# A four-layer graph network on eight cores: steps of one node tile, a centred projection, an f16 spread of reciprocals, and the third layer rectified in its bank

### Which function is being tuned?

```python
def layer0(h):                      # graph attention, then a GIN block
    h = einsum('bmi,ih->bmh', h, Wp) + bp
    scores = leaky(h @ a_src [:, :, None] + h @ a_dst [:, None, :], 0.2)
    scores = where(A <= 0, fill, scores)
    h_gat = relu(layernorm(einsum('bmn,bnh->bmh', softmax(scores) * A, h), gat_g, gat_b))
    h_gin = (1 + eps) * h_gat + A @ h_gat
    z = relu(layernorm(h_gin @ W1 + b1, mlp_g, mlp_b))
    return relu(z @ W2 + b2 + h_gat)
def layer1(h):                      # edge attention from an ordinal of each edge
    att = softmax(where(adj > 0, e[cumsum order], NEG), axis=1)
    return diag(att) * (h @ W[0]) + offdiag(att) @ (h @ W[1]) + bias
def layer2(h):                      # Chebyshev terms of L = I - D^-1/2 A D^-1/2
    return relu(h @ W0 + (L @ h) @ W1 + ((2 L L - I) @ h) @ W2 + bias)
def layer3(h):                      # attention over pairs of nodes
    g = h @ others_weight
    att = softmax(where(adj > 0, leaky(u1[idx1] + u2[idx2], 0.1), NEG), axis=1)
    return att @ g + h @ self_weight
for layer in (layer0, layer1, layer2, layer3):
    x = x + layer(relu(layernorm(x)))
```

### Which lines change?

- The second half of layer 2 (`l2_scale`): ScalarE writes the scaled and rectified result back into the PSUM bank instead of into `y["n"]`, and VectorE adds it to x from the bank.
- The steps that looped over four node tiles are split into one step for each tile, so that ORDER can place them one by one.
- The projection weights and their bias are multiplied by a centring matrix on TensorE (`centre`), from the transposed weights that are loaded already, so each projected row has mean zero. `heads_gain` no longer subtracts a mean: one instruction for all four tiles in place of four. One 128x128 matrix less is loaded.
- `recip_row` spreads the reciprocals of the degrees by eight f16 matmuls (high and low part) in place of four f32 ones, and comes behind `root_row`.
- In layer 3 the negated maximum is computed directly, and the step `pair_share` is folded into `pair_shares`.
- The ORDER lists of all engines but SyncE are rearranged.

```diff
--- before.py
+++ after.py
-WPT, L3OT, WP, WZ, WO2, L1A, L1B, L2A, L2B, L2C, L3O, L3S = range(12)
-FIRST_MATRICES = 3
-ROWS, COLUMNS, BIASES, MATRICES = 4, 8, 5, 12
+WPT, L3OT, WZ, WO2, L1A, L1B, L2A, L2B, L2C, L3O, L3S = range(11)
+FIRST_MATRICES = 2
+ROWS, COLUMNS, BIASES, MATRICES = 4, 8, 5, 11
...
+COUNT_TILES, DEGREE_TILES, EDGE_TILES, MASK_TILES, SCORE_TILES, EXP_TILES, WEIGH_TILES, HEAD_TILES = (
+    tuple(f"{name}_{t}" for t in range(4))
+    for name in ("counts", "degrees", "edges", "gat_mask", "scores", "exp", "weigh", "heads"))
...
-        s_root.0 s_root.1 x_apply.0 x_apply.1 x_turn.0 counts x_turn.1 scores.0 adj_high0 project.0
-        exp.0 scores.1 project.1 exp.1 adj_high1 heads_root.0 degrees edge_exp gat_out.0 recip_row
-        degree_root heads_root.1 gin.0 deg_row gat_out.1 root_row f_root.0 gin.1 edge_high mlp_apply.0
...
+        s_root.0 s_root.1 x_apply.0 x_apply.1 x_turn.0 counts_0 counts_1 counts_2 counts_3 scores_0.0
+        x_turn.1 scores_1.0 project.0 scores_2.0 degrees_0 scores_3.0 exp_0.0 exp_1.0 exp_2.0 adj_high0
+        exp_3.0 degrees_1 scores_0.1 scores_1.1 project.1 exp_0.1 exp_1.1 adj_high1 scores_2.1 exp_2.1
+        scores_3.1 exp_3.1 degrees_2 heads_root.0 degrees_3 edge_exp gat_out.0 degree_root heads_root.1
+        gin.0 deg_row gat_out.1 root_row f_root.0 gin.1 recip_row edge_high mlp_apply.0 att_0 mlp_turn.0
...
-        x_stats.0 own_share x_join.0 x_stats.1 own_eye x_join.1 s_root.0 score_weights x_shift.0
-        s_root.1 x_apply.0 x_shift.1 own_eye_low x_apply.1 pair_weights edges biases score_src.0
-        bias_low gat_mask count16 scores.0 row_starts column_counts negmax.0 row_ends pick late_0
-        negmax2.0 late_1 scores.1 score_src.1 weigh.0 recip.0 negmax.1 pick_ends negmax2.1 edge_args
-        late_2 edge_max recip2.0 late_4 heads_stats.0 edge_max2 heads_join.0 edge_negmax heads_var.0
-        weigh.1 heads_gain.0 heads_root.0 degree_recip heads_shift.0 heads_stats.1 recip.1 degree_high
-        heads_join.1 recip2.1 ordinal heads_gain.1 heads_var.1 degrees edge_sum degree_low degree_roots
-        heads_root.1 root_high late_rows root_low heads_shift.1 cap edge_sum2 late_share number
...
+        x_stats.0 own_share x_join.0 x_stats.1 s_root.0 x_join.1 x_apply.0 x_shift.0 score_weights
+        s_root.1 own_eye x_shift.1 centre x_apply.1 edges_0 edges_1 gat_mask_0 gat_mask_1 edges_2 biases
+        edges_3 scores_0.0 score_src.0 bias_low scores_1.0 gat_mask_2 gat_mask_3 count16 scores_2.0
+        scores_3.0 scores_0.1 negmax.0 row_starts negmax2.0 row_ends scores_1.1 pick scores_2.1
+        score_src.1 pick_ends late_0 weigh_0.0 scores_3.1 weigh_1.0 weigh_2.0 negmax.1 edge_args
+        negmax2.1 late_1 recip.0 late_2 edge_max late_4 recip2.0 weigh_3.0 edge_max2 column_counts
+        edge_negmax weigh_0.1 pair_weights heads_stats.0 weigh_1.1 heads_join.0 weigh_2.1 heads_var.0
+        heads_gain.0 weigh_3.1 heads_root.0 recip.1 heads_shift.0 edge_sum recip2.1 late_rows
+        own_eye_low degree_high ordinal edge_sum2 heads_stats.1 heads_gain.1 heads_join.1 degree_low
+        heads_var.1 degrees degree_recip cap heads_root.1 degree_roots heads_shift.1 recip_high
+        root_high recip_low root_low number edge_recip mlp_stats.0 edge_recip2 late_share mlp_join.0
...
-        l1_join.1 own.0 m_root.1 l1_shift.1 l1_apply.1 l1_out.0 l2_stats.0 l1_low.1 l2_join.0 own.1
-        n_root.0 l2_shift.0 l2_apply.0 l2_low.0 l1_out.1 l2_stats.1 lap.0 l2_join.1 n_root.1 u_low.0
...
-        l2_shift.1 late_none l2_apply.1 l2_low.1 l2_out_a.0 l3_stats_a.0 l2_out_b.0 l3_stats_b.0 lap.1
-        l3_join.0 pair_masks p_root.0 u_low.1 l3_apply.0 l3_shift.0 column_none late_mask l2_out_a.1
...
+        l2_low.0 l2_stats.1 l2_join.1 pair_masks lap.0 column_none late_mask n_root.1 l2_shift.1
+        l2_apply.1 u_low.0 l2_low.1 l2_out_b.0 lap.1 l2_out_a.0 l3_stats_a.0 l3_stats_b.0 l3_join.0
+        p_root.0 u_low.1 l3_shift.0 l3_apply.0 l2_out_a.1 l3_stats_a.1 l2_out_b.1 l3_stats_b.1 l3_join.1
...
-        fill_0 score_weights warm_up pair_weights x_turn.0 fill_1 x_turn.1 score_cols.0 score_rows.0
-        fill_late_0 fill_late_1 fill_2 edge_starts project.0 fill_3 score_rows.1 project.1 fill_late_2
-        score_cols.1 fill_late_3 weigh.0 heads.0 picked weigh.1 heads.1 recip_row gin.0 deg_row root_row
-        mlp_in.0 gin.1 edge_turn mlp_base.0 mlp_in.1 att_0 mlp_turn.0 att_1 mlp_out.0 att_2 mlp_base.1
...
+        fill_0 score_weights fill_1 centre warm_up x_turn.0 score_rows.0 score_cols.0 fill_2 fill_3
+        x_turn.1 project.0 score_rows.1 edge_starts score_cols.1 fill_late_0 fill_late_1 fill_late_2
+        fill_late_3 weigh_0.0 weigh_1.0 weigh_2.0 pair_weights project.1 weigh_3.0 heads_0.0 heads_1.0
+        heads_2.0 weigh_0.1 heads_3.0 weigh_1.1 weigh_2.1 picked weigh_3.1 heads_0.1 heads_1.1 heads_2.1
+        heads_3.1 gin.0 deg_row mlp_in.0 root_row gin.1 recip_row edge_turn mlp_base.0 mlp_in.1 att_0
...
+            pool.memset(most[:], 1.0 - 1.0 / P).then_inc(S["pool_chain"], 1)
...
+            pool.affine_select(out=centre[:], in_=most[:], pattern=[[-1, P]], compare_op=ALU.is_equal,
+                               fill=-1.0 / P, base=0, channel_multiplier=1)
...
+                elif name in DEGREE_TILES:
+                    t = tile_of(name)
+                    act.wait_ge(S[f"adj_n{t}_loaded"], 16)
+                    act.activation(scratch[:, t], adj_n[:, t], ACT.Copy,
+                                   accum_out=small[:, K_DEG, t:t + 1]).then_inc(S["deg_made"], 1)
...
+                elif name == "recip_row":
+                    act.wait_ge(S["row_spread"], ROW_COUNT[name])
+                    act.activation(recip_row[:], bank_c[1][:], ACT.Copy, scale=1.0 / SPLIT).then_inc(S["row_made"], 1)
+                elif name in ("deg_row", "root_row"):
+
+                    to, b = {"deg_row": (deg_row, bank_b[1]), "root_row": (root_rows, bank_c[1])}[name]
+                    act.wait_ge(S["row_spread"], ROW_COUNT[name])
+                    act.activation(to[:], b[:], ACT.Copy).then_inc(S["row_made"], 1)
...
-                        ins = act.activation(y["n"][:, q, t], b[q][:, t * P:(t + 1) * P], ACT.Relu,
-                                             scale=small[:, K_D, t:t + 1])
+                        c = slice(t * P, (t + 1) * P)
+                        ins = act.activation(b[q][:, c], b[q][:, c], ACT.Relu, scale=small[:, K_D, t:t + 1])
...
+                elif name == "centre":
+
+                    dve.wait_ge(S["centred"], 1)
+                    dve.tensor_copy(w_p[:], bank_c[1][:, 0:P])
+                    dve.tensor_copy(bias[B_P:B_P + 1], bank_c[1][B_P:B_P + 1, P:2 * P]).then_inc(S["w_p"], 1)
...
+                elif name == "recip_high":
+                    after("deg_recip")
+                    done(dve.tensor_scalar(recip_hl[:, 0], small[:, K_DREC], SPLIT, None, ALU.mult), "recip_high")
+                elif name == "recip_low":
+                    after("recip_high")
+                    dve.scalar_tensor_tensor(out=recip_hl[:, 1], in0=small[:, K_DREC], scalar=SPLIT,
+                                             in1=recip_hl[:, 0], op0=ALU.mult, op1=ALU.subtract).then_inc(
+                        S["deg_parts"], 1)
...
-                elif name == "edges":
-
-                    for t in range(T):
-                        dve.wait_ge(S[f"adj_n{t}_loaded"], 16)
-                        dve.tensor_scalar(edge[:, t], adj_n[:, t], 0.0, None, ALU.is_gt).then_inc(S["edges"], 1)
-                elif name == "gat_mask":
-
-                    dve.wait_ge(S["edges"], T)
-                    for t in range(T):
-                        dve.tensor_scalar(gat_mask[:, t], edge[:, t], 0.0, MASKED, ALU.is_equal,
-                                          ALU.mult).then_inc(S["gat_masked"], 1)
+                elif name in EDGE_TILES:
+                    t = tile_of(name)
+                    dve.wait_ge(S[f"adj_n{t}_loaded"], 16)
+                    dve.tensor_scalar(edge[:, t], adj_n[:, t], 0.0, None, ALU.is_gt).then_inc(S["edges"], 1)
+                elif name in MASK_TILES:
+                    t = tile_of(name)
+                    dve.wait_ge(S["edges"], t + 1)
+                    dve.tensor_scalar(gat_mask[:, t], edge[:, t], 0.0, MASKED, ALU.is_equal,
+                                      ALU.mult).then_inc(S["gat_masked"], 1)
...
                     dve.wait_ge(S["rows_loaded"], 16)
-                    after(f"g_mv.{q}")
-                    for t in range(T):
-                        ins = dve.scalar_tensor_tensor(out=y["g"][:, q, t], in0=bank_a[q][:, t * P:(t + 1) * P],
-                                                       scalar=mv["g"][:, q, t, 0:1], in1=rows[:, R_GG],
-                                                       op0=ALU.subtract, op1=ALU.mult)
-                    done(ins, f"g_gain.{q}")
+                    done(dve.tensor_tensor(y["g"][:, q], tiled(bank_a[q][:]),
```

(132 more changed lines are left out.)

145 lines of the change are left out of this document (53 added, 92 removed).

### What does the profiler show before the change?

The page is one execution under the profiler, slowest core; times in us unless marked ns, Lnnn a source line. Parts: engine busy times, 40 slices in busy tenths (PEclk is TensorE's granted clock), DMA queues, the critical chain, the costliest instruction groups (busy, mean ns, idle before and its releaser), DMA issues.

```text
span 101.5 us, 2270 instructions; the slowest of 8 cores (100.7 to 101.5 us)
## 1 busy us (share of the span) xinstructions
PE 93.5 (92%) x759; PEld 70.8 (70%) x759; DVE 81.1 (80%) x382; ACT 64.3 (63%) x171; POOL 18.1 (18%) x31
## 2 busy tenths in 40 slices
PE   3999989999999999989999999999999979789970
PEld 1357737869889767666665674769958967769960
DVE  2469599999999999994899969572787876989990
ACT  3137778999999939297996453803471373689410
POOL 7600000394044221300222300040022000000000
PEclk9999999999999999999999999999999999999999
DMA  1997982000000000000000000000000000000024
GB/s 37 266 140 185 398 351 82 0 0 3 0 0 6 0 0 3 0 0 6 0 0 0 0 0 0 6 0 3 0 0 0 6 0 0 0 0 0 6 68 142
DMA packets 2181, 4.34 MB, mean 43 GB/s; under 512 B 373, under 2 KB 1018, under 8 KB 2042
## 3 DMA queue, kind: packets, MB, share of 16 engines
q1 hardware_dynamic: 1882, 4.00, 13.2%
q10 hardware_dynamic: 288, 0.20, 0.9%
HBM read 3.68 MB, written 0.52 MB: 41 GB/s over the span
## 4 chain that ended last, share of the span: by engine, by line
PE 41%; DVE 25%; ACT 15%; DMA 10%; issue 4%; SPq 2%
DMA adj_n<-adj_rows 10%; PE bank L1241 8%; PE bank L1258 4%; PE bank L1432 4%; PE bank L1306 4%; PE bank L1384 4%; ACT att_t L431 3%; ACT s_e L486 3%; PE bank L1247 3%; PE bank L1248 3%; ACT s_e L480 3%; DVE g_pt L904 2%; PE bank L1263 2%; DVE s_t L943 2%; DVE g_y L928 2%
## 5 line engine op out<-in xcount | busy, mean ns | idle before, releaser
L1106 PE MATMUL bank<-ones 128*128 128x512 f16 x33 | 10.7, 468 | 2.1 <-POOL eps_col L313 1.6
L1106 PEld LDWEIGHTS bank<-ones 128*128 128x128 f16 x33 | 3.6, 120 | 6.9 <-issue 3.1
L342 POOL TENSOR_TENSOR adj_hl<-adj_t,adj_hl 128x1024 f16<-128x1024 f32 x2 | 4.3, 2141 | 20.5 <-ACT adj_hl L400 20.5
L1306 PE MATMUL bank<-s_h,g_pt 128*128 128x128 f32 x64 | 7.6, 277 | 0.0
L1306 PEld LDWEIGHTS bank<-s_h,g_pt 128*128 128x128 f32 x64 | 7.3, 192 | 0.2 <-DVE g_pt L904 0.2
L1241 PEld LDWEIGHTS bank<-w,s_e 128*128 128x128 f32 x48 | 6.1, 192 | 1.1 <-issue 0.5
L1241 PE MATMUL bank<-w,s_e 128*128 128x128 f32 x48 | 6.5, 279 | 0.1
L1247 PE MATMUL bank<-adj_hl,s_e 128*128 128x512 f16 x16 | 6.1, 381 | 0.0
L1248 PE MATMUL bank<-adj_hl,s_e 128*128 128x512 f16 x16 | 6.1, 379 | 0.0
L480 ACT ACTIVATE s_e<-s_t,s_s 128x512 f32<-128x512 f32 x8 | 5.1, 714 | 1.2 <-DVE s_s L887 1.2
L371 POOL TENSOR_TENSOR s_t<-s_e,deg_row 128x512 f32<-128x512 f32 x2 | 2.7, 1354 | 17.4 <-ACT s_e L514 17.4
(11 more groups left out here) (313 smaller groups left out, 273.5 us busy)
## 6 DMA issues: line engine op xcount, KB each, us to landing
adj_n<-adj_rows SPq DMA_DIRECT2D x4, 256.0 KB, 9.4
adj_t<-adj_cols SPq DMA_DIRECT2D x1, 1024.0 KB, 10.8
w<-weights SPq DMA_DIRECT2D x1, 576.0 KB, 11.7
x_all<-x SPq DMA_DIRECT2D x2, 256.0 KB, 3.9
out<-x_all SPq DMA_DIRECT2D x4, 128.0 KB, 2.3
rows<-vectors SPq DMA_DIRECT2D x1, 256.0 KB, 9.5
w<-weights ACTq DMA_DIRECT2D x1, 192.0 KB, 4.9
cols<-columns ACTq DMA_DIRECT2D x1, 4.0 KB, 3.2
```

The lines of the kernel that those rows point to most:

```text
L1106: pe.matmul(b[:], ones16[:], ones16[:].unsqueeze(1).broadcast_to([P, T, P]), start=True, stop=True)
L1306: ins = pe.matmul(bank_a[q][:, t * P:(t + 1) * P], g_pt[:, q, j, t * P:(t + 1) * P], s_h1[:, q, j], start=(j == 0), stop=(j == T - 1))
```

### How long did it take before?

| what | value |
| --- | --- |
| time, median of 2 runs | 105.46 us (103.58 and 107.35) |
| profiled execution, its time | 103.47 us |
| its span (slowest core; all cores 100.7 to 101.5) | 101.5 us |
| PE / PEld busy | 93.5 us (92%) / 70.8 us (70%) |
| DVE busy | 81.1 us (80%) |
| ACT busy | 64.3 us (63%) |
| POOL busy | 18.1 us (18%) |
| chain that ended last, shares | PE 41%, DVE 25%, ACT 15%, DMA 10% |
| granted TensorE clock | 1.00 |

### What did the forecast say?

VectorE was taken to set the pace from 12.85 to 46 us: about 0.7 us net there, perhaps 0.3 us from fewer waits, 0.9 to 1.0 us off the profiled 103.5 us. Predicted 102.5 us, between 101.0 and 104.6.

### Faster or slower?

Run time went up by 1.1%.

| what | before | after |
| --- | --- | --- |
| median, on the same chip | 103.59 us (10 runs) | 104.42 us (11 runs, 104.10 to 105.18) |
| ratio after/before, 95% interval | | 1.011 [1.0076, 1.0143] |
| profiled execution, its time | 103.47 us | 104.56 us |
| its span, slowest core (all cores) | 101.5 us (100.7 to 101.5) | 102.8 us (101.1 to 102.8) |

The account below looks back on a forecast made before the run.

Parts of the forecast that it names:

- Behind the last add nothing changes: From the last add to the end: the prediction has no term for this tail; its 2.7 us were carried over silently.
- VectorE sets the pace up to 46 us, so time taken off it is won: From 12.85 to 46 us: VectorE, busy 32.62 of 33.15 us, sets the pace; net about 0.7 us less.
- Merging the gain step: VectorE before 46 us: eight gain instructions, 2.2 us, become two over a whole bank, 1.4 us; 0.8 us go.
- An earlier first score and fewer waits give 0.3 us more: Up to 46 us: ScalarE's earlier first score and fewer waits between steps may add 0.3 us; VectorE idles 0.5 us.
- From 62 to 82 us nothing: TensorE is busy 20.00 of 20.00 us there with the same matmuls, so nothing is won.
- at the end 0.1 us at most: From 87.3 to 98.4 us: TensorE is busy 10.69 of 11.1 us; fewer small VectorE pair steps give 0.1 us at most.
- the rectifying in the bank within 0.1 us: Layer 2's rectifying into the bank keeps the instruction counts: nothing beyond 0.1 us either way.
- The strongest way to the other side: Earlier pair mask and late_mask, degree sums among scores: VectorE stalls TensorE from 62 us; two 1.2 us stalls give 105 us; slower: 0.07.

### Why the kernel got slower where a gain was forecast

**The main cause.** The loss is one instruction fetch of VectorE that falls among the packets of the last store. The change gave VectorE 444 records instead of 439 (waits counted; the busy ones are 374 instead of 382), and that moves the point at which its next block of instructions is fetched: from 103 us, after the end of the kernel before, to about 100.1 us on the slowest core. The fetch is a packet of 8,192 bytes, and behind it one sixteenth of the store, 8 data packets and their semaphore write, ends 0.9 to 1.6 us after the rest. On the slowest core the fetch is on record for 1.44 us; the last store takes 3.5 us from issue to landing, where the longest took 2.5 us before, and the kernel ends 3.9 us after its last add instead of 2.7 us, while the last add itself ends at 98.94 us (98.80 us before). Three runs show that this is the cause and not a companion:

- the changed kernel with 8 one-column memsets more on VectorE took 103.43 us (ratio to before 0.9984 [0.9952, 1.0015], where the change alone has 1.011 [1.0076, 1.0143]); its longest store took 2.1 us on the slowest core;
- the same number of tiny instructions more on ScalarE left it at 104.55 us (1.0083 [1.0044, 1.0122]), its longest store at 3.4 us;
- the kernel before, with 5 memsets more on VectorE and nothing else changed, took 104.85 us (1.0109 [1.0043, 1.0176]), with a longest store of 3.4 us on core 7 and of 3.9 us on the slowest, core 5.

On the slowest cores of the profiled runs the longest landing separates the kernels without exception: 2.0 to 2.6 us in the four without a late fetch (before, before with the merged gain step, and two changed kernels with more VectorE instructions), 3.4 to 4.0 us in the four with one. What stays open is the size of the delay: on seven cores of the changed kernel the fetch is on record for 0.31 to 0.93 us, and the share behind it is 0.9 to 1.5 us late.

The Trainium skill, "DMA: Bandwidth & Descriptors", section "Queues, rings and completion order", says that queue row 14 is the runtime's own, for refills among others, that each DMA engine takes turns between its rows packet by packet, and that a transfer's semaphore increment lands only behind that engine's earlier writes. The trace agrees as far as it goes: one packet of row 14, 1.44 us long on the slowest core, and nine packets, one engine's share out of 16, the first of which starts within 0.01 us of its end on all eight cores. The Trainium skill, "Runtime: NRT & Kernel Launch", section "Instruction fetch mechanics", calls the cost of such a refill mostly hidden. No run here shows a cost of a fetch in mid-kernel; for the one under the last store the measurement differs, 1.1% of the time, and the measurement decides.

**Where the steps of the prediction stood.**

- *Behind the last add nothing changes.* The sum never priced the tail at all; it carried the 2.7 us over silently. This is the step that turned a level result into a slower one: plus 1.2 us on the slowest profiled core, 0.9 us in the median of the cores. The fetch count on the page (5 on queue 14) and the changed number of VectorE instructions were the two things that could have raised the question.
- *VectorE sets the pace up to 46 us, so time taken off it is won.* This failed, and is why the forecast gain of 0.9 to 1.0 us is missing once the fetch is out of the way (103.43 us against 103.63 us, an interval of minus 0.5% to plus 0.2%). That VectorE would lose some 0.7 us of work there was right: it is busy 31.58 us of 33 where it was 32.47 us. But most of the time turned into idle time, for a wait that the forecast left out. It set TensorE aside because TensorE pads with matmuls that nobody reads. In the kernel before the last of these ends by 21 us; from 27 to 46 us TensorE is busy 18.70 of 19.00 us with work that is needed, and VectorE 18.62. The chain that ended last in the kernel before does run over VectorE there, over both gain steps (start us, us, engine, line):

```profile
30.88 1.03 DVE g_y L928 x4
...
35.33 0.86 DVE g_y L928 x3
```

  But TensorE was 0.1 us behind: VectorE's next step on the second graph's bank started 0.09 us after the matmuls into it ended, by the trace's modelled ends. Merging the gain step, the largest term of the sum, was tested by itself. Put into the old kernel alone (which then keeps the mean of each row) it took 0.87 us off VectorE and gave a ratio of 1.001 [0.9978, 1.0043]. Behind the first gain step VectorE then idled 0.23 us for those matmuls; behind the second, its step on 128x4 elements took 0.41 us instead of 0.15 us and ended with a GpSimd step of 1.16 us that it overlapped. Some 0.3 us reached the last add. In the changed kernel with 8 memsets more, so without the late fetch, VectorE idles 0.22 us for the same matmuls. With four instructions again for each gain step, 0.39 us more work for VectorE, this wait shrank to 0.02 us, the last add came 0.2 us later, and the ratio moved only from 0.9984 to 0.9989. On the way through the same stretch the chain that ended last of the changed kernel runs over ScalarE from 15 to 28.6 us and almost wholly over TensorE from there to 46 us. Some of its longest pieces (start us, us, engine, line):

```profile
24.60 1.51 ACT s_e L508 x4
26.12 0.95 ACT adj_hl L422
27.06 0.62 ACT s_e L502
27.77 0.82 ACT s_e L508 x2
28.63 0.66 PE bank L1340 x4
...
30.88 3.57 PE bank L1347 x32
```

  No VectorE piece stands in it between 15 and 46 us. In the list of waits of the same stretch it is VectorE that waits for TensorE:

```profile
DVE g_pt L937 <- PE bank L1340: 0.5, 1, 0.5
...
DVE g_stats L849 <- PE bank L1347: 0.2, 1, 0.2
```

  What the first of these two waits took of the saved time wasn't isolated.

- *An earlier first score and fewer waits give 0.3 us more.* The first score did come earlier, 0.3 us after the start of the last adjacency tile's edge mask instead of 2.1 us. But ScalarE ends its exponentials at 30.1 us instead of 28.3 us, for the second graph's transposed copy (0.60 us), two degree sums (0.8 us each) and the second half of the adjacency's high part (1.05 us) now stand between the first score and the last exponential. VectorE's scan for the edge numbers starts 26.7 us after the start of that mask (26.3 us before). From the start of that mask to the last add it takes 85.8 to 86.6 us on the cores of the changed kernel and 85.9 to 86.7 us on those before, medians 86.2 and 86.1 us: the early start is given back in full. How much of that is ScalarE's order wasn't isolated. Moving the degree sums and that half back to the end of the exponentials, alone, took 110.25 us, in part for the reason that follows in the last section.
- *From 62 to 82 us nothing; at the end 0.1 us at most; the rectifying in the bank within 0.1 us.* All three held: TensorE is busy 19.94 of 20.00 us in that stretch (20.00 before), its first layer 3 step starts at 87.43 us against 87.29 us, from there to the end of the last add it takes 11.51 us in both kernels, and ScalarE's rectifying instructions take 342 ns each where they took 366 ns.
- *The strongest way to the other side: the pair mask and the degree sums stall TensorE.* The stall of TensorE at 62 us didn't happen in the changed kernel. The time went to 104.4 us by another way than the one named; that it still lies between the stated 101.0 and 104.6 us is luck.

### What carries over to other kernels?

A change in the number of instructions of an engine can move an instruction fetch under the last store, and here that alone cost 1.1%; so before a small loss is put down to the change itself, compare issue to landing of the last store in both traces, and see whether an instruction packet lies in it. Some tiny instructions early on the engine that fetches then separate the two effects, and they can win the time back. And neither a busy share of 98% nor a place on the chain that ended last gives a step its full price: the gain steps stood on that chain, and of 0.87 us taken off them some 0.3 us reached the end. Before a saving is priced, look at each wait behind the step for what comes second: how long ahead of its use the other engine's result is ready (0.09 us here), and which step of another engine will now overlap.

### What did the runs show of the hardware?

- The block that queue 14 fetched for VectorE is 8,192 bytes and took 0.31 to 1.44 us beside the stores, by core, in the changed kernel; the fetches on queue 8, whose engine the records do not name, are 16,384 bytes. Only a fetch between the last store's issue and its landing showed in the time: the one at 95.0 to 96.4 us in the changed kernel with 8 more memsets, and the one at 96.9 to 98.0 us in the kernel before, left every store's landing at 2.7 us or less on every core.
- A VectorE multiply of 128x4 elements with both inputs in SBUF took 2.03 us instead of 0.16 us when a GpSimd tensor step of 2.13 us had begun 0.11 us earlier; both ended at 32.0 us. This was with the degree sums and half of the adjacency's high part moved back to the end of ScalarE's exponentials. The Trainium skill, "SBUF — State Buffer", section "SBUF: two separate sides", describes an exclusive lock on a port pair that these two engines share, held for a whole instruction. The trace agrees: the small step ended with the big one.
- In the same run TensorE, idle for 2.4 of the 3.3 us to 38.3 us, was granted 0.50 of its clock, its level of 1.2 GHz, from 38.2 to 41.5 us while busy throughout, and full clock (2.4 GHz) again from 41.6 us; this stretch is part of the 6 us that the reordering cost.
- VectorE's instruction of 128x128 elements from a PSUM bank (subtract, then multiply) took 343 ns on average when it subtracted the mean of each row, read from memory, and 278 ns when it subtracted the constant 0.0.
